# Second layer's product as two side by side, and GpSimd's four steps spread over VectorE's turn

## The chip, the core and the metric

One core of one Trainium2 chip runs the whole program. The metric is the time of one execution on the device in microseconds. The engines are TensorE (PE, with its weight loads as PEld), VectorE (DVE), ScalarE (ACT), GpSimd (POOL) and SyncE (SP), which here only issues DMAs. They run their own instruction streams and wait for each other by counting semaphores, all written out by hand.

## The reference

Two layers. The first is a graph convolution on 8x8 windows (x is 16x48x32x32, so 256 windows of 64 nodes), the second a convolutional LSTM that scans the 32 rows forward and backward.

```python
y = affine(conv1x1(x, fc1_w, fc1_b), fc1_s, fc1_t)
nodes = windows(y)                              # 256 windows, 64 nodes, 48 channels
idx = knn_idx(nodes, 9)                         # 9 nearest nodes, on normalized channels
feat = concat([x_i, x_j - x_i])                 # 96 channels per edge
h = gelu((feat @ ew.T + eb) * es + et)          # 96 channels
h = max over the 9 neighbours
x1 = affine(conv1x1(h, fc2_w, fc2_b), fc2_s, fc2_t) + x       # 48 channels
# then the scan over the rows of x1, both ways
gates = conv1d(concat([x1_row, h]), w_mid) + b; i, f, g, o = split(gates)
c = sigmoid(f) * c + sigmoid(i) * tanh(g); h = sigmoid(o) * tanh(c)
out = relu(batchnorm(w_proj @ [h_forward, h_backward])) + x1
```

The change lies around the line that makes x1.

## The kernel before

The program has three stages: a start (first layer's product, norms, splits), the window stage, and the scan.

The window stage takes 32 groups of 8 windows (512 nodes, `GN`; half of it, 256, is `HG`), one per turn, in a software pipeline: `turn(j, b)` of each engine lists its steps, with `nth(j, b, k)` for the group that lies k turns ahead or behind. Turns 2 to 23 run in a loop of two turns with register addresses; the first two and the last eight are unrolled. In a turn, for group g:

- VectorE: four maxima over neighbours (L1151, 0 to 3), between them for group g+1 the two halves of `one_hot` (L1136) and for group g+3 the top-k search in two parts (MAX8 at L1119, index search at L1127), at the end `self_max` (L1143). Order: maxima 0, one_hot 0, MAX8, maxima 1, one_hot 1, index search, maxima 2, maxima 3, self_max.
- TensorE: `gather` 0 to 3 (L607, eight matmuls each), and between them edges_rest (L578) and own (L592) of g+1, edges (L568, L570) of g+2, `fc2` (L615) of g-1 behind gather 2, and `keys` (L555) of g+4 behind gather 3, which wait for the index search. Each gather releases one gelu.
- ScalarE: gelu 0, ab_low, self_gelu, gelu 1, `x1_high` (L827) of g-2, gelu 2, `fc2_out` (L821) of g-1, gelu 3, `ab_high` (L794) of g+2, which edges_rest waits for. Gelu t+2 needs maxima t, as two buffers alternate.
- GpSimd: waits for both one_hots of the turn, then `x1_low` (L1026) of g-2, then `residual` (L1021) of g-1.
- SyncE: loads and stores of the turn in order: y_hl, xres (L314), store of the indices, two stores of x1 (L339), keys, spread of the indices.

x1 of a group is `side` (fc2's product, scaled and shifted) plus `xres` (x). For the scan it is split into a high part (fp32r, on partitions 64 to 111 of `xh`, by `x1_high`) and the rest (x1 minus the high part, on partitions 0 to 47, by `x1_low`). All of `side`, `xres` and `x1t` lie on partitions 64 to 111, with 512 columns. The first scan steps run beside the last of these steps; GpSimd's `h_parts` (L1047, L1049) split the scan's state.

The lines of the two products that the prediction compares, fc2 (L615) and the projection in the scan (L706):

```python
pe.matmul(p_out[HALF:TOP, :], w2_sb[:, :], hmax[:, b], start=True, stop=True)
# project: for q in range(2):
mm = pe.matmul(p_y[b][HALF * q:HALF * q + HALF, :], wp_sb[:, :], hp[:, b, q],
               start=True, stop=True)
```

Of the kernel before, what the change touches and what calls it, by code (L numbers as in the profile page):

```python
# [14 lines left out]
F32 = mybir.dt.float32  # L15
# [39 lines left out]
def build(nc, xs, xrow, w1, ones_sel, col1, jcol, wedge, edge_scale, edge_shift, ident9, w2, col2,  # L55
# [8 lines left out]
    with ExitStack() as ctx:  # L64
# [29 lines left out]
        with ExitStack() as sx:  # L94
            a = sb_in(sx)
            wl_raw = a("wl_raw", [P, 3, 2, 2, TAPS, TOP], F32)
            wl_head = a("wl_head", [P, 2, 2, 2, TAPS, TOP], F32R)
            x1t = a("x1t", [P, 2, GN], F32)
# [9 lines left out]
        with ExitStack() as s01:  # L108
            a = sb_in(s01)
            jcol_sb = a("jcol_sb", [P, 1], F32)  # L110
            we_hi = a("we_hi", [P, 3, O], F32R)
            we_lo = a("we_lo", [P, 3, O], F32R)
            w2_sb = a("w2_sb", [O, C], F32)
            col2_sb = a("col2_sb", [P, 3], F32)
            t2 = a("t2", [P, 2], F32)

            with ExitStack() as s1:
                a = sb_in(s1)
                y_hl = a("y_hl", [P, 2, GN], F32R)
# [12 lines left out]
                side = a("side", [P, GN], F32)  # L132
                xres = a("xres", [P, 2, GN], F32)
# [43 lines left out]
        def gate_banks(k, d):  # L177
# [12 lines left out]
            self_mm self_gel z_done gelus maxed self_maxed fc2_done z2_ready x1_sum x1_hi x1_split  # L190
# [53 lines left out]
        def by_row(t):  # L244
            return t.rearrange("c (h r w) -> c h r w", h=2, w=W)
# [10 lines left out]
        def _(sp):  # L256
# [52 lines left out]
            def load_xres(g, b, n):  # L309

                if later(g, 2):
                    sp.wait_ge(S["x1_sum"], g - 1)
                wr, p = place(g)
                sp.dma_start(xres[HALF:TOP, b], xrow[:, reg(wr * PAIRS + p, 0, 1)].rearrange("c o n -> c (o n)")) \  # L314
                    .then_inc(S[f"xres_loaded{b}"], 16)
# [17 lines left out]
            def store_x1(g, b, n):  # L333
# [3 lines left out]
                for h in range(2):  # L337
                    dst = x1_d[reg(wr * WS, 0, WS), :, reg(p, h * PAIRS, 1)]
                    sp.dma_start(dst.rearrange("r c o w -> c (r o) w"),  # L339
                                 x1t[HALF:TOP, b].rearrange("c (h r w) -> c h r w", h=2, w=W)[:, h]) \  # L340
# [173 lines left out]
        def _(pe):  # L514
# [96 lines left out]
            def fc2(g, b, n):  # L611
# [3 lines left out]
                pe.matmul(p_out[HALF:TOP, :], w2_sb[:, :], hmax[:, b], start=True, stop=True) \  # L615
                    .then_inc(S["fc2_done"], 1)
# [145 lines left out]
        def _(act):  # L762
# [54 lines left out]
            def fc2_out(g, b, n):  # L817
                act.wait_ge(S["fc2_done"], g + 1)
                if later(g):
                    act.wait_ge(S["x1_sum"], g)  # L820
                act.activation(side[HALF:TOP], p_out[HALF:TOP, :], ACT.Identity, bias=t2[HALF:TOP, 1:2],  # L821
                               scale=col2_sb[HALF:TOP, 1:2]).then_inc(S["z2_ready"], 1)
# [103 lines left out]
        def _(pool):  # L926
# [5 lines left out]
            pool.wait_ge(S["pads_set"], 3)  # L932
            pool.memset(inv_hl[:].bitcast(F32), 0.0).then_inc(S["pads_set"], 1)
# [62 lines left out]
            def scan_weights(part):  # L996
# [5 lines left out]
                pool.wait_ge(S["x1_sum"], GROUPS - 6 + part)  # L1002
# [25 lines left out]

            def turn(j, b):
                if exists(nth(j, b, 1)[0]):  # L1030
                    pool.wait_ge(S["onehots"], nth(j, b, 2)[0] * 2)
                for k, stage in ((-2, x1_low), (-1, residual)):
                    if exists(nth(j, b, k)[0]):
                        stage(*nth(j, b, k))
                if isinstance(j, int) and GROUPS - 6 <= nth(j, b, 0)[0] < GROUPS - 4:
                    scan_weights(nth(j, b, 0)[0] - (GROUPS - 6))

# [15 lines left out]
            x1_low(GROUPS - 2, 0, GROUPS // 2 - 1)  # L1053
            h_parts(0, 0)
            residual(GROUPS - 1, 1, GROUPS // 2 - 1)
            h_parts(0, 1)
            h_parts(1, 0)
            h_parts(1, 1)
            x1_low(GROUPS - 1, 1, GROUPS // 2 - 1)
# [9 lines left out]
        def _(dve):  # L1069
# [132 lines left out]
            dve.tensor_tensor(t2[HALF:TOP, 0:1], col2_sb[HALF:TOP, 0:1], col2_sb[HALF:TOP, 1:2], ALU.mult) \  # L1202
                .then_inc(S["t2_ready"], 1)
            dve.wait_ge(S["t2_ready"], 1)
            dve.tensor_tensor(t2[HALF:TOP, 1:2], t2[HALF:TOP, 0:1], col2_sb[HALF:TOP, 2:3], ALU.add) \
# [178 lines left out]
```

## Time and profile before

| | us |
|---|---|
| median of 3 runs (lowest, highest) | 663.52 (662.24, 664.86) |
| profiled execution, in all | 665.82 |
| its span from first to last instruction | 664.0 |

| engine | busy us | share | instructions |
|---|---|---|---|
| PE | 587.6 | 88% | 3340 |
| VectorE | 509.7 | 77% | 970 |
| ScalarE | 434.2 | 65% | 607 |
| GpSimd | 230.8 | 35% | 233 |

The chain that ended last is for 60% TensorE and for 15% VectorE. The mean granted clock of TensorE is 0.948. A timeline row has the start in us from the start of the span, the duration, the engine, the line, the operation, output and input with their shapes, and the count of merged instructions; "idle before" names what ended the idle time. Ends of matmuls are modelled, and the recorded span of a VectorE instruction overlaps the next by a little.

### The profile page before, as it was taken

Reading aid. Unit: us, or ns where it says so; the run is one execution under the profiler, and the core shown is the slowest. Engines: PE = TensorE matmul, PEld = TensorE weight load, DVE = VectorE, ACT = ScalarE, POOL = GpSimd, SP = SyncE. Lnnn points to the kernel's source line nnn. Section 1 sums busy time; section 2 is a strip of 40 time slices with the busy share of each in tenths; the row PEclk is TensorE's granted clock in tenths of the full one; section 3 lists DMA queues with packets and bytes.
Section 4 is the critical chain, followed back from the end, with each engine's and each line's share of the span. In section 5 each row is a group of like instructions: output and inputs, shape, how many; then the busy total and the mean of one; then the engine's idle time right before and its main releaser. Section 6 shows DMA issues by size and latency. Waiting matters only on the chain.

```text
span 664.0 us, 12344 instructions
## 1 busy us (share of the span) xinstructions
PE 587.6 (88%) x3340; PEld 336.4 (51%) x3340; DVE 509.7 (77%) x970; ACT 434.2 (65%) x607; POOL 230.8 (35%) x233
## 2 busy tenths in 40 slices
PE   5946699999999999948988899999999999989970
PEld 1212455555555555524554556666666555555530
DVE  2688699999999999964999666666767666755676
ACT  3723278888888888845895655565565565545555
POOL 2650022222222222220935544444444343333310
PEclk9969599999999999987999899999999999989995
DMA  8847755555655655595441222222112222286616
GB/s 224 261 116 207 196 127 131 138 136 137 134 137 136 137 137 136 135 181 130 106 103 25 48 61 50 49 50 49 47 32 57 80 62 70 77 164 122 145 57 190
DMA packets 99556, 75.99 MB, mean 114 GB/s; under 512 B 52098, under 2 KB 81284, under 8 KB 99188
## 3 DMA queue, kind: packets, MB, share of 16 engines
q1 hardware_dynamic: 98756, 71.94, 44.6%
q10 hardware_dynamic: 768, 3.67, 2.1%
q8 instruction: 15, 0.25, 0.2%
q14 instruction: 17, 0.14, 0.1%
HBM read 49.08 MB, written 22.15 MB: 107 GB/s over the span
## 4 chain that ended last, share of the span: by engine, by line
PE 60%; DVE 15%; DMA 8%; issue 7%; SPq 5%; ACT 5%; POOL 0%; ACTq 0%; DVEq 0%; POOLq 0%
PE pz L607 14%; PE pz L695 8%; PE pz L674 7%; PE pz L689 5%; PE p_edge L695 4%; PE p_out L615 4%; DVE hmax L1151 4%; PE p_edge L674 3%; DMA y_d<-y 3%; PE p_edge L689 2%; PE p_edge L568 2%; PE p_edge L578 2%; PE p_edge L570 2%; DVE onehot L1136 2%; DMA ht<-xh 2%
## 5 line engine op out<-in xcount | busy, mean ns | idle before, releaser
L1151 DVE TENSOR_REDUCE hmax<-gel 96x128 f32<-96x1024 f32 x128 | 153.6, 1204 | 23.7 <-ACT gel L814 23.6
L814 ACT ACTIVATE gel<-pz 96x1024 f32<-96x1024 f32 x128 | 130.7, 1022 | 49.1 <-PE pz L607 43.5
L1026 POOL TENSOR_TENSOR xh<-x1t,xh 48x512 f32 (+1 forms) x32 | 40.7, 1272 | 159.1 <-DVE onehot L1136 156.5
L1047 POOL CAST ht<-h 48x512 fp32r<-48x512 f32 x62 | 37.5, 605 | 154.6 <-DVE h L1257 154.6
L695 PE MATMUL pz<-ht,w_xh 128*112 128x512 f32 x258 | 73.0, 419 | 5.9 <-DMA ht<-xh 5.9
L1049 POOL TENSOR_TENSOR ht<-h,ht 48x512 fp32r<-48x512 f32 x62 | 73.4, 1185 | 5.0
L674 PE MATMUL pz<-xh,w_xh 128*112 128x512 f32 (+1 forms) x258 | 70.3, 410 | 0.3 <-DVE w_xh L1161 0.3
L607 PE MATMUL pz<-onehot,ab_hi 64*96 64x512 f32 x256 | 60.9, 472 | 2.7 <-ACT gel L814 2.5
L695 PEld LDWEIGHTS pz<-ht,w_xh 128*112 128x112 f32 x258 | 42.6, 178 | 33.1 <-issue 20.3
L875 ACT ACTIVATE pz<-c 48x512 f32<-48x512 f32 x43 | 25.7, 597 | 48.2 <-DVE c L1250 48.2
L674 PEld LDWEIGHTS pz<-xh,w_xh 128*112 128x112 f32 x258 | 46.7, 181 | 17.3 <-issue 0.7
L1257 DVE SCALAR_TENSOR_TENSOR h<-tgo,pz 48x512 f32<-48x512 f32 x43 | 29.7, 690 | 30.2 <-ACT pz L875 30.2
L1239 DVE SCALAR_TENSOR_TENSOR cu<-pz,c 48x512 f32<-48x512 f32 x43 | 29.9, 694 | 28.2 <-ACT pz L865 28.1
L1021 POOL TENSOR_TENSOR x1t<-side,xres 48x512 f32<-48x512 f32 x32 | 42.4, 1324 | 26.0 <-ACT side L821 23.7
L607 PE MATMUL pz<-onehot,ab_lo 64*96 64x512 f32 x256 | 51.3, 395 | 0.0
L607 PE MATMUL pz<-ident,ab_lo 64*96 64x512 f32 x256 | 51.1, 395 | 0.0
L607 PE MATMUL pz<-ident,ab_hi 64*96 64x512 f32 x256 | 51.0, 394 | 0.0
L1136 DVE TENSOR_SCALAR onehot<-ib,jcol_sb 128x1024 fp32r<-128x1024 uint16 x64 | 48.1, 752 | 0.6 <-DMA ib<-idx_d 0.6
L568 PE MATMUL p_edge<-we_hi,y_hl 97*128 97x192 f32 x128 | 33.6, 299 | 11.1 <-DMA y_hl<-y_d 11.1
L865 ACT ACTIVATE pz<-pz 112x512 f32<-112x512 f32 x43 | 24.7, 574 | 27.6 <-PE pz L695 27.3
L607 PEld LDWEIGHTS pz<-onehot,ab_hi 64*96 64x96 f32 x256 | 20.8, 158 | 41.4 <-issue 33.4
L881 ACT ACTIVATE he<-h 48x512 fp32r<-48x512 f32 x62 | 39.1, 631 | 1.5
(141 smaller groups left out, 1221.0 us busy)
## 6 DMA issues: line engine op xcount, KB each, us to landing
ib<-idx_d SPq DMA_DIRECT2D x64, 256.0 KB, 4.2
y_d<-y SPq DMA_DIRECT2D x32, 192.0 KB, 3.2
y_hl<-y_d SPq DMA_DIRECT2D x32, 192.0 KB, 3.9
hist_d<-h SPq DMA_DIRECT2D x62, 96.0 KB, 1.9
hp<-hist_d SPq DMA_DIRECT2D x30, 192.0 KB, 2.7
kr<-xn_d SPq DMA_DIRECT2D x32, 98.0 KB
xn_d<-x_in SPq DMA_DIRECT2D x32, 96.0 KB, 2.3
kl<-xn_d SPq DMA_DIRECT2D x32, 96.0 KB
```

Of the source, the lines that this page charges most:

```text
L568: pe.matmul(o, lhs, we_hi[0:O + 1, 0:2].rearrange("p a o -> p (a o)"), start=(t % 2 == 0), stop=False, skip_group_check=True)
L607: mm = pe.matmul(pz[0:O, 2 * (t % 2) + s, :], part[rows, b, t, which], moving[rows], start=(n == 0), stop=(n == 3))
L674: pe.matmul(gate_banks(k, d)[m][0:TOP, :], w_xh[:, 0, d, m, t], rhs, start=(t == 0), stop=False)
L689: pe.matmul(gate_banks(k, d)[m][0:TOP, :], w_e[rows, d, m, t], moving(src, rows, t), start=False, stop=False)
L695: mm = pe.matmul(gate_banks(k, d)[m][0:TOP, :], w_xh[:, 1, d, m, t], moving(ht, slice(0, P), t), start=False, stop=(t == TAPS - 1))
L814: act.activation(gel[:, t % 2], pz[0:O, 2 * (t % 2):2 * (t % 2) + 2, :], ACT.Gelu) \
L881: act.activation(h_slots(he, HALF, d), h2[0:C, d].rearrange("p (b w) -> p b w", w=W), ACT.Copy) \
L1021: pool.tensor_tensor(x1t[HALF:TOP, b], side[HALF:TOP], xres[HALF:TOP, b], ALU.add) \
L1026: pool.tensor_tensor(slots(0, g), by_row(x1t[HALF:TOP, b]), slots(HALF, g).bitcast(F32), ALU.subtract).then_inc(S["x1_split"], 1)
L1049: pool.tensor_tensor(h_slots(ht, HALF, d), columns(h2[0:C, d]), h_slots(ht, 0, d).bitcast(F32), ALU.subtract).then_inc(S["h_lo"], 1)
L1136: dve.tensor_scalar(onehot[:, b, 2 * half:2 * half + 2], ib[:, b, 2 * half:2 * half + 2], jcol_sb[:, 0:1], None, ALU.is_equal).then_inc(S[ ...
L1151: dve.tensor_reduce(dst, gel[:, t % 2].rearrange("p w (r c k) -> p w r c k", r=WS, k=KN), AX_X, ALU.max).then_inc(S["maxed"], 1)
```

## The change

The second layer's product is written as two products of 256 columns, one to the output rows 0 to 47 and one to the rows 64 to 111 of `p_out`. `side`, `xres` and `x1t` then hold the first half of a group's columns on partitions 0 to 47 and the second half on 64 to 111, with 256 columns. `fc2_out` and `residual` work on 112 partitions and 256 columns; `xres` is loaded by two DMAs; partitions 32 to 63 of it are set to zero once at the start. `x1_high` becomes two copies. The rest becomes three steps on GpSimd: a cast of the first half to fp32r into a new tile `x1c` (so that both inputs of the subtraction lie on the same partitions), the rest of the first half, and the rest of the second half. GpSimd's order in a turn: cast of g-2 after the previous turn's `self_max`, first rest of g-2 after one_hot 0, after one_hot 1 the sum of g-1 and the second rest of g-2.

```diff
-                pe.matmul(p_out[HALF:TOP, :], w2_sb[:, :], hmax[:, b], start=True, stop=True) \
-                    .then_inc(S["fc2_done"], 1)
+                for h in range(2):
+                    mm = pe.matmul(p_out[HALF * h:HALF * h + C, 0:HG], w2_sb[:, :], hmax[:, b, HG * h:HG * h + HG],
+                                   start=True, stop=True, skip_group_check=True)
+                mm.then_inc(S["fc2_done"], 1)
...
+                for h in range(2):
+                    sp.dma_start(xres[HALF * h:HALF * h + C, b],
+                                 xrow[:, reg(wr * PAIRS + p, 0, 1), HG * h:HG * h + HG].rearrange("c o n -> c (o n)")) \
+                        .then_inc(S[f"xres_loaded{b}"], 16)
...
+                act.activation(side[0:TOP], p_out[0:TOP, 0:HG], ACT.Identity, bias=t2[0:TOP, 1:2],
+                               scale=col2_sb[0:TOP, 1:2]).then_inc(S["z2_ready"], 1)
...
-                act.activation(slots(HALF, g), by_row(x1t[HALF:TOP, b]), ACT.Copy).then_inc(S["x1_hi"], 1)
+                act.activation(slots(HALF, g)[:, 0], by_row(x1t[0:C, b]), ACT.Copy)
+                act.activation(slots(HALF, g)[:, 1], by_row(x1t[HALF:TOP, b]), ACT.Copy).then_inc(S["x1_hi"], 1)
...
+            pool.memset(xres[32:HALF], 0.0).then_inc(S["gap_set"], 1)
+            pool.wait_ge(S["gap_set"], 1)
...
             def residual(g, b, n):
                 pool.wait_ge(S["z2_ready"], g + 1)
-                pool.wait_ge(S[f"xres_loaded{b}"], n * 16 + 16)
+                pool.wait_ge(S[f"xres_loaded{b}"], n * 32 + 32)
                 if later(n):
                     pool.wait_ge(S[f"x1_stored{b}"], n * 32)
-                pool.tensor_tensor(x1t[HALF:TOP, b], side[HALF:TOP], xres[HALF:TOP, b], ALU.add) \
+                if later(g):
+                    pool.wait_ge(S["x1_half"], g)
+                pool.tensor_tensor(x1t[0:TOP, b], side[0:TOP], xres[0:TOP, b], ALU.add) \
                     .then_inc(S["x1_sum"], 1)
 
-            def x1_low(g, b, n):
+            def x1_cast(g, b, n):
+                pool.wait_ge(S["x1_sum"], g + 1)
+                if later(g):
+                    pool.wait_ge(S["x1_split"], g)
+                if exists(g + 2):
+                    pool.wait_ge(S["self_maxed"], g + 2)
+                passed(pool, "pool_passed")
+                pool.tensor_copy(x1c[0:C], x1t[0:C, b]).then_inc(S["x1_cast"], 1)
+
+            def x1_low_first(g, b, n):
+                pool.wait_ge(S["x1_cast"], g + 1)
+                pool.tensor_tensor(slots(0, g)[:, 0], by_row(x1t[0:C, b]), by_row(x1c[0:C]).bitcast(F32),
+                                   ALU.subtract).then_inc(S["x1_half"], 1)
+
+            def x1_low_second(g, b, n):
                 pool.wait_ge(S["x1_hi"], g + 1)
-                pool.tensor_tensor(slots(0, g), by_row(x1t[HALF:TOP, b]), slots(HALF, g).bitcast(F32),
+                pool.wait_ge(S["x1_half"], g + 1)
+                if exists(g + 1):
+                    pool.wait_ge(S["x1_sum"], g + 2)
+                pool.tensor_tensor(slots(0, g)[:, 1], by_row(x1t[HALF:TOP, b]), slots(HALF, g)[:, 1].bitcast(F32),
                                    ALU.subtract).then_inc(S["x1_split"], 1)
 
             def turn(j, b):
+                def on(k, stage):
+                    if exists(nth(j, b, k)[0]):
+                        stage(*nth(j, b, k))
+
+                on(-2, x1_cast)
+                if exists(nth(j, b, 1)[0]):
+                    pool.wait_ge(S["onehots"], nth(j, b, 1)[0] * 2 + 1)
+                on(-2, x1_low_first)
                 if exists(nth(j, b, 1)[0]):
                     pool.wait_ge(S["onehots"], nth(j, b, 2)[0] * 2)
-                for k, stage in ((-2, x1_low), (-1, residual)):
-                    if exists(nth(j, b, k)[0]):
-                        stage(*nth(j, b, k))
+                on(-1, residual)
+                on(-2, x1_low_second)
```

The scaling of the scan's weights on GpSimd waits for `x1_split` instead of `x1_sum`, and the calls behind the last turn follow the same order, with waits between GpSimd's own steps.

## Rows read from the trace of the kernel before

**Rows 1.** Busy time by stretch: window, length, busy of each engine, PE clock, DMA share.
```profile
145.00:219.00 74.00, 73.41 (x576) 43.09 (x574) 71.20 (x170) 65.87 (x82) 22.27 (x18) 1.00 0.58 136
285.00:310.00 25.00, 13.80 (x94) 7.70 (x90) 10.22 (x26) 9.49 (x12) 4.66 (x4) 0.73 0.81 148
```

**Rows 2.** Timeline of VectorE: maxima 0 of turns 2 and 24, one turn, last self_max.
```profile
99.04 1.21 DVE L1151 TENSOR_REDUCE hmax<-gel 96x128 f32<-96x1024 f32 x1
...
263.99 1.22 DVE L1151 TENSOR_REDUCE hmax<-gel 96x128 f32<-96x1024 f32 x1
265.12 0.74 DVE L1136 TENSOR_SCALAR onehot<-ib,jcol_sb 128x1024 fp32r<-128x1024 uint16 x1
...
267.44 0.74 DVE L1136 TENSOR_SCALAR onehot<-ib,jcol_sb 128x1024 fp32r<-128x1024 uint16 x1
...
268.76 0.22 DVE L1127 FIND_INDEX8 idx<-val,p_keys 128x8 uint16<-128x64 f32 x1
268.90 1.19 DVE L1151 TENSOR_REDUCE hmax<-gel 96x128 f32<-96x1024 f32 x1
270.28 1.22 DVE L1151 TENSOR_REDUCE hmax<-gel 96x128 f32<-96x1024 f32 x1 [0.18 <-ACT gel L814]
271.61 0.69 DVE L1143 TENSOR_TENSOR hmax<-hmax,selfg 96x512 f32<-96x512 f32 x1
272.21 1.21 DVE L1151 TENSOR_REDUCE hmax<-gel 96x128 f32<-96x1024 f32 x1
...
280.46 1.21 DVE L1151 TENSOR_REDUCE hmax<-gel 96x128 f32<-96x1024 f32 x1
...
361.63 1.30 DVE L1143 TENSOR_TENSOR hmax<-hmax,selfg 96x512 f32<-96x512 f32 x1
```

**Rows 3.** Timeline of TensorE: the same turn, fc2 of turn 25, one projection.
```profile
267.02 1.06 PE L615 MATMUL p_out<-hmax,w_sb 96*48 96x512 f32 x2
268.01 0.48 PE L607 MATMUL pz<-onehot,ab_hi 64*96 64x512 f32 x2
...
269.11 0.69 PE L555 MATMUL p_keys<-kr,kl 128*64 128x64 f32 x16
...
270.50 0.40 PE L607 MATMUL pz<-ident,ab_lo 64*96 64x512 f32 x2
271.00 0.62 PE L578 MATMUL p_edge<-ab_hi,minus 128*128 128x384 f32 x2
...
304.66 1.94 PE L615 MATMUL p_out<-hmax,w_sb 96*48 96x512 f32 x2
...
524.45 1.08 PE L706 MATMUL p_out<-hp,wp_sb 96*64 96x512 f32 x4
```

**Rows 4.** Timeline of ScalarE: gelu 0 of two turns, and the turn between.
```profile
262.84 1.02 ACT L814 ACTIVATE gel<-pz 96x1024 f32<-96x1024 f32 x1
...
267.13 1.02 ACT L814 ACTIVATE gel<-pz 96x1024 f32<-96x1024 f32 x1 [0.46 <-PE pz L607]
268.18 0.77 ACT L821 ACTIVATE side<-p_out,t,col_sb 48x512 f32<-48x512 f32 x1
269.23 1.02 ACT L814 ACTIVATE gel<-pz 96x1024 f32<-96x1024 f32 x1 [0.27 <-PE pz L607]
270.14 0.80 ACT L794 ACTIVATE ab_hi<-p_edge 128x768 fp32r<-128x768 f32 x1
271.01 1.02 ACT L814 ACTIVATE gel<-pz 96x1024 f32<-96x1024 f32 x1
```

**Rows 5.** Timeline of GpSimd: the same turn, and the rest at the stage's end.
```profile
268.89 1.20 POOL L1026 TENSOR_TENSOR xh<-x1t,xh 48x512 f32 x1 [5.85 <-DVE onehot L1136]
270.16 1.28 POOL L1021 TENSOR_TENSOR x1t<-side,xres 48x512 f32<-48x512 f32 x1
...
361.18 1.21 POOL L1026 TENSOR_TENSOR xh<-x1t,xh 48x512 fp32r<-48x512 f32 x1 [0.75 <-ACT xh L827]
```

**Rows 6.** Timeline of SyncE's issues in the same turn.
```profile
266.82 0.33 SPq L314 DMA_DIRECT2D xres<-xrow  x1
```

More of the change, by code:

```diff
@@ L97, in build @@
             wl_head = a("wl_head", [P, 2, 2, 2, TAPS, TOP], F32R)
-            x1t = a("x1t", [P, 2, GN], F32)
+            x1t = a("x1t", [P, 2, HG], F32)
+            x1c = a("x1c", [P, HG], F32R)
         x1r = sb("x1r", [P, H // 2, B * W], F32)
@@ L131, in build @@
                 kr = a("kr", [P, 2, GN], F32)
-                side = a("side", [P, GN], F32)
-                xres = a("xres", [P, 2, GN], F32)
+                side = a("side", [P, HG], F32)
+                xres = a("xres", [P, 2, HG], F32)
                 ab_hi = a("ab_hi", [P, 2, Q, 2, O], F32R)
@@ L189, in build @@
             topk_parts topk_done idx_stored0 idx_stored1 idx_here onehots edge_mm edge_rest ab_high ab_low
-            self_mm self_gel z_done gelus maxed self_maxed fc2_done z2_ready x1_sum x1_hi x1_split
+            self_mm self_gel z_done gelus maxed self_maxed fc2_done z2_ready x1_sum x1_hi x1_cast x1_half x1_split gap_set
             x1_stored0 x1_stored1 sp_passed dve_passed pool_passed
@@ L244, in by_row @@
         def by_row(t):
-            return t.rearrange("c (h r w) -> c h r w", h=2, w=W)
+            return t.rearrange("c (r w) -> c r w", w=W)
         def h_slots(t, first, d):
@@ L313, in load_xres @@
                 wr, p = place(g)
-                sp.dma_start(xres[HALF:TOP, b], xrow[:, reg(wr * PAIRS + p, 0, 1)].rearrange("c o n -> c (o n)")) \
-                    .then_inc(S[f"xres_loaded{b}"], 16)
+                for h in range(2):
+                    sp.dma_start(xres[HALF * h:HALF * h + C, b],
+                                 xrow[:, reg(wr * PAIRS + p, 0, 1), HG * h:HG * h + HG].rearrange("c o n -> c (o n)")) \
+                        .then_inc(S[f"xres_loaded{b}"], 16)
             def store_idx(g, b, n):
@@ L339, in store_x1 @@
                     sp.dma_start(dst.rearrange("r c o w -> c (r o) w"),
-                                 x1t[HALF:TOP, b].rearrange("c (h r w) -> c h r w", h=2, w=W)[:, h]) \
+                                 by_row(x1t[HALF * h:HALF * h + C, b])) \
                         .then_inc(S[f"x1_stored{b}"], 16)
@@ L1000, in scaled @@
                     pool.wait_ge(S["wl_scaled"], n)
-                pool.wait_ge(S["x1_sum"], GROUPS - 6 + part)
+                pool.wait_ge(S["x1_split"], GROUPS - 7 + part)
                 if part == 0:
@@ L1035, in turn, with last_x1 @@
+                on(-2, x1_low_second)
                 if isinstance(j, int) and GROUPS - 6 <= nth(j, b, 0)[0] < GROUPS - 4:
                     scan_weights(nth(j, b, 0)[0] - (GROUPS - 6))
+            def last_x1(g, b):
+                x1_cast(g, b, g // 2)
+                x1_low_first(g, b, g // 2)
+                x1_low_second(g, b, g // 2)
             scan_state()
@@ L1052, in _ @@
             turns(pool, turn)
-            x1_low(GROUPS - 2, 0, GROUPS // 2 - 1)
+            x1_cast(GROUPS - 2, 0, GROUPS // 2 - 1)
+            x1_low_first(GROUPS - 2, 0, GROUPS // 2 - 1)
+            pool.wait_ge(S["x1_half"], GROUPS - 1)
             h_parts(0, 0)
+            pool.wait_ge(S["h_lo"], 1)
             residual(GROUPS - 1, 1, GROUPS // 2 - 1)
+            x1_low_second(GROUPS - 2, 0, GROUPS // 2 - 1)
+            pool.wait_ge(S["x1_split"], GROUPS - 1)
             h_parts(0, 1)
@@ L1058, in _ @@
             h_parts(1, 1)
-            x1_low(GROUPS - 1, 1, GROUPS // 2 - 1)
+            pool.wait_ge(S["h_lo"], 4)
+            last_x1(GROUPS - 1, 1)
+            pool.wait_ge(S["x1_split"], GROUPS)
             with pool.Fori(1, H // 2 - 1) as j:
@@ L1201, in _ @@
             dve.wait_ge(S["consts1"], 8 * 16)
-            dve.tensor_tensor(t2[HALF:TOP, 0:1], col2_sb[HALF:TOP, 0:1], col2_sb[HALF:TOP, 1:2], ALU.mult) \
+            dve.tensor_tensor(t2[0:TOP, 0:1], col2_sb[0:TOP, 0:1], col2_sb[0:TOP, 1:2], ALU.mult) \
                 .then_inc(S["t2_ready"], 1)
             dve.wait_ge(S["t2_ready"], 1)
-            dve.tensor_tensor(t2[HALF:TOP, 1:2], t2[HALF:TOP, 0:1], col2_sb[HALF:TOP, 2:3], ALU.add) \
+            dve.tensor_tensor(t2[0:TOP, 1:2], t2[0:TOP, 0:1], col2_sb[0:TOP, 2:3], ALU.add) \
                 .then_inc(S["t2_ready"], 1)
```

2 lines of the change are left out of this document (removed).

## The prediction

> **What bounds the kernel now.** I read the page first, then the table of stretches, then the timeline of one turn engine by engine, and last the waits of each engine. The stage that the change touches runs from 82 to 363 us; in its steady part TensorE is busy 73.41 of 74 us, VectorE 71.20, ScalarE 65.87, GpSimd 22.27 [rows 1]. Three engines near full mean that the shares decide nothing: the turn has to be followed as a loop. A turn is the distance between two first maxima of VectorE; from turn 2 to turn 24 there are 22 turns of (280.46 - 99.04)/22 = 8.246 us [rows 2].
>
> Two loops lie close together. Loop A: gelu 3 ends at 269.23 + 1.02 = 270.25, then ab_high, 270.14 to 270.94, then edges_rest at 271.00, and from there TensorE works without a gap through own, gather 1, edges, gather 2, fc2 and gather 3, whose end releases the next gelu 3 [rows 3, 4]. fc2 lies in it with 268.01 - 267.02 = 0.99 us [rows 3]. VectorE sees this loop as a wait: its maxima 2 ends at 270.09, and as its instructions normally begin some 0.09 before the recorded end of the one ahead (265.12 against 263.99 + 1.22), maxima 3 could begin at 270.01; it begins at 270.28, 0.03 after gelu 3. So VectorE loses 0.27 a turn there [rows 2, 4].
>
> Loop C does not contain fc2: the index search ends at 268.98 on VectorE, keys start at 269.11 on TensorE, gather 0 behind them ends at 270.50 + 0.40 = 270.90, gelu 0 runs 271.01 to 272.03, and VectorE's first maxima starts at 272.21, from which VectorE runs without a stall to the next index search [rows 2 to 4]. The slack of this loop is what lies between gelu 0 and the first maxima beyond the 0.03 that such a hand-over takes: 272.21 - 272.03 - 0.03 = 0.15 in this turn and 263.99 - 263.86 - 0.03 = 0.10 in the one before [rows 2, 4]. The two kinds of turn alternate.
>
> **Part 1, the product.** fc2 becomes two products of 256 columns on output rows 0 to 47 and 64 to 111. This kernel has the same pattern already: the projection issues two products with 96 rows to the two halves of the output rows, 512 columns each, and its four matmuls span 1.08 us, against 1.06 for the two matmuls of today's one fc2 [rows 3]. So the two halves run beside each other, and fc2 shrinks with its columns. Bounds for the time that it takes of TensorE: 0.50 (half) to 0.99 (not beside each other at all, the same columns in sequence). I take 0.57, near the lower end because the projection's row is the same form, plus a little for what does not scale. It frees 0.42 in loop A. Worth that much it is not: loop C gives only 0.15 and 0.10, mean 0.125, and VectorE alone 0.27. So from turn 2 to turn 24 the gain is 22 x 0.125 = 2.75 us, and any fc2 of 0.84 or shorter gives it. What is late next is gelu 0, behind the index search, the keys and gather 0.
>
> The static turns that follow, 24, 26 and 27, take part with about 0.2 each; I add 0.6 for these three. In turn 25 the matmuls run at a granted clock of 0.73 on the mean of that stretch, behind the loads of the scan's weights, and fc2 takes 1.94 us there [rows 1, 3]; it is on the chain that ended last, and half of it saves about 0.9. The loads themselves are issued as before and hide nothing of this.
>
> **Part 2, ScalarE.** The scaled copy `fc2_out` keeps its columns' price but has 256 instead of 512: 0.77 [rows 4] becomes somewhere between 0.39 and 0.77, and I take 0.56, nearer to the middle as a fixed part is likely. `x1_high` turns from one copy into two of half the size: between nothing more (if columns alone count) and 0.77 more (a whole `fc2_out`, the nearest row); I take 0.2, as the columns stay the same. It stands ahead of gelu 2, which today idles 0.46 waiting for TensorE [rows 4]; that covers it. What goes beyond 0.46, at most 0.31, would delay gelu 2, which ends at 268.15 where maxima 2 begins only at 268.90 [rows 2, 4]. Cost zero at both ends.
>
> **Part 3, GpSimd.** Today a rest (1.20) and a sum (1.28), both begun after the second one_hot of the turn; the sum ends at 271.44, only 0.17 before self_max on VectorE [rows 2, 5]. After it: cast, first rest, sum over 112 rows, second rest, each with 256 columns. No record has just this form; the bounds are half of today's sum, 0.64, and all of it, 1.28, and I take 0.7, near the half, as the number of columns is what halves. The cast reads one input instead of two, so at most about 0.64; I take 0.35. In the loop GpSimd begins 0.71 after the one_hot that it waits for (268.18 to 268.89) [rows 2, 5], the price of its sequencer. With t = 0 at the first maxima: cast from about 0.3 to 0.65, at worst 0.95, and one_hot 0 begins at 265.12 - 263.99 = 1.13; first rest from 1.87 + 0.7 = 2.57 to 3.3, and one_hot 1 begins at 3.45; sum when `fc2_out` is ready, from about 4.9 to 5.6; second rest to at most 7.0, and self_max begins at 271.61 - 263.99 - 0.27 = 7.35 [rows 2]. So none meets an instruction of VectorE that it could delay, with margins of 0.15 to 0.3. Added waits: behind GpSimd's wait for the previous self_max only its own four steps queue; behind the wait for one_hot 0 the first rest, whose readers come a scan later. VectorE and TensorE wait for none of these in the loop (own of the next turn needs `fc2_out`, which is earlier). Cost zero, bounds 0 to 0.3 a turn.
>
> **Part 4, queues and ends.** SyncE issues one more load of xres a turn, 0.33 like the present one, which is out at 267.15; the next in the queue, the store of the indices, waits for the index search until 268.98 anyway [rows 2, 6]. So nothing, and without that room 0.33 on a path (indices to one_hot) that is needed two turns later. The extra memset lies in the start, where GpSimd waits for a load: nothing. At the end of the stage, self_max of turn 31 takes 1.30 instead of 0.69 because GpSimd's rest (1.21, from 361.18) runs at that time [rows 2, 5]; VectorE's first scan step follows it directly. With the first rest and the sum earlier, this falls away: 0.6. Around turns 26 and 27 the weight scaling on GpSimd moves too and collides with VectorE a little otherwise: 0, bounds -0.5 to +0.5. The scan is not changed.
>
> Sum: 2.75 + 0.6 + 0.9 + 0.6 = 4.85, taken as 4.8. The profiled execution has a span of 664.0 and 665.82 in all, 2.3 above the median 663.52 of the runs; I subtract from the median: 658.7, a span of 659.2.
>
> **The rivals.** (a) VectorE becomes the bound: if gelu 0 also moves up (ab_high is earlier, and gelu 0 begins only 0.07 after it today [rows 4]), the turn loses the whole 0.27: 22 x 0.27 = 5.9 instead of 2.75, time 655.5. Against it: gelu 0 follows the end of gather 0 by 0.11, and that is tied to the index search. (b) The two halves do not overlap in TensorE, or the freed 0.42 only lengthens TensorE's wait ahead of the keys because loop C has no slack after all: only the end and a piece of turn 25 are left, 0.6 to 1, time 662.7. For it: the slack of 0.10 to 0.15 is of the size of a hand-over that I may have read too short. (c) Slower: the first rest meets one_hot 1, or the second meets self_max. Place: t = 3.45 and 7.35. Price: a self_max that met a GpSimd rest took 0.6 longer [rows 2, 5]; say 0.4 a turn less the 0.125, so 22 x 0.275 = 6, less 1.5 of the ends: 668. It decides once the first rest takes longer than 0.88, or GpSimd begins more than 0.9 after one_hot 0. Today's order keeps clear of both, and the margins of the new one are small; but shorter steps and two fences by waits speak against.
> The Trainium skill, "SBUF — State Buffer", on the shared port pair, says that VectorE and GpSimd hold one pair as an exclusive lock and the loser blocks for the whole instruction; by it a meeting that blocks for a whole step of 0.7 in every turn would give 22 x (0.7 - 0.125) = 12.7 more, less 1.5, so 674.7 as an estimate. The trace agrees with the lock at the end of the stage, 1.30 against 0.69, and shows maxima that keep their 1.19 to 1.22 beside GpSimd [rows 2, 5].
>
> **How the numbers follow.** Forecast 0.56, (a) 0.08, (b) 0.23, (c) 0.13. The range goes from 655.0, below (a), to 665.0, above (b) and the small cases of (c). A measurement of this kernel tells about 0.5% from no change, 3.3 us, so 660.2 is the border. Faster: the forecast less its weak end, and (a), 0.61. Same: (b) and that weak end, 0.26. Slower: 0.13.
>
> **What would show it.** Turns of about 8.12 us; no idle time of VectorE ahead of maxima 3, and instead a short one ahead of the first maxima, ended by gelu 0; TensorE waiting longer for the index search ahead of the keys; four matmuls of fc2 that together span about 0.65; the first rest over before one_hot 1; one_hot at 0.74 and self_max at 0.69 throughout, the last one too. The prediction is wrong if one_hot or self_max grow in the loop, if the fc2 matmuls still span 1.06, or if the turn stays at 8.25 with VectorE waiting at another place.

## The result, and the profile after

The changed kernel takes 661.07 us on the median of 20 runs against 662.54 for the kernel before in the same series; the ratio is 0.9953 with an interval of 0.993 to 0.9976, so 3.1 us (1.6 to 4.6) are gained. This ratio leaves out four runs of the changed kernel, of 664.2 to 668.05 us, which count as slow, and none of the kernel before; over all 20 runs of each the means, 661.02 and 662.92, differ by only 1.9. The forecast was 658.7, a gain of 4.8. By the bound of 0.5% set ahead the result is just inside "same", to which the forecast had given 0.26, against 0.61 for "faster".

The table of stretches after, with the columns of [rows 1]; the steady part now has TensorE at 70.82 of 74 us and GpSimd at 28.91, and turn 25 has the same low clock as before:

```profile
145.00:219.00 74.00, 70.82 (x603) 43.79 (x601) 72.05 (x173) 66.03 (x91) 28.91 (x37) 1.00 0.59 137
285.00:310.00 25.00, 15.41 (x98) 9.38 (x96) 12.05 (x28) 10.93 (x16) 4.08 (x6) 0.73 0.75 154
```

The timeline of VectorE after: maxima 0 of turns 2 and 24 (the first row and the last but one), between them two turns, and the last self_max, as in [rows 2]:

```profile
98.50 1.22 DVE L1198 TENSOR_REDUCE hmax<-gel 96x128 f32<-96x1024 f32 x1 [0.17 <-ACT gel L819]
...
259.94 0.69 DVE L1190 TENSOR_TENSOR hmax<-hmax,selfg 96x512 f32<-96x512 f32 x1
260.86 1.22 DVE L1198 TENSOR_REDUCE hmax<-gel 96x128 f32<-96x1024 f32 x1 [0.23 <-ACT gel L819]
...
264.30 0.74 DVE L1183 TENSOR_SCALAR onehot<-ib,jcol_sb 128x1024 fp32r<-128x1024 uint16 x1
...
265.76 2.32 DVE L1198 TENSOR_REDUCE hmax<-gel 96x128 f32<-96x1024 f32 x2
268.20 0.69 DVE L1190 TENSOR_TENSOR hmax<-hmax,selfg 96x512 f32<-96x512 f32 x1
268.86 1.22 DVE L1198 TENSOR_REDUCE hmax<-gel 96x128 f32<-96x1024 f32 x1
...
276.81 1.21 DVE L1198 TENSOR_REDUCE hmax<-gel 96x128 f32<-96x1024 f32 x1
...
356.11 0.69 DVE L1190 TENSOR_TENSOR hmax<-hmax,selfg 96x512 f32<-96x512 f32 x1
```

From turn 2 to turn 24, maxima 0 to maxima 0, a turn takes (276.81 - 98.50)/22 = 8.105 us; from the self_max of turn 1 to that of turn 23, which is used for all kernels below, it is 8.116, against 8.246 before. Maxima 2 and 3 now stand as one row of 2.32: the wait ahead of maxima 3 (0.18 in [rows 2]) is gone. In its place VectorE waits ahead of maxima 0 for gelu 0, in every second turn only: 260.86 with 0.23, and none at 268.86. So the turns alternate between 8.21 and 8.01. The last self_max takes 0.69 instead of 1.30.

TensorE, ScalarE and GpSimd in these turns, from their timelines:

```profile
255.61 0.64 PE L619 MATMUL p_out<-hmax,w_sb 96*48 96x256 f32 x4
...
257.64 0.69 PE L558 MATMUL p_keys<-kr,kl 128*64 128x64 f32 x16 [0.29 <-DVE idx L1174]
258.43 0.47 PE L610 MATMUL pz<-onehot,ab_hi 64*96 64x512 f32 x2
...
265.90 0.69 PE L558 MATMUL p_keys<-kr,kl 128*64 128x64 f32 x16 [0.34 <-DVE idx L1174]
266.51 0.47 PE L610 MATMUL pz<-onehot,ab_hi 64*96 64x512 f32 x2
...
299.31 1.09 PE L619 MATMUL p_out<-hmax,w_sb 96*48 96x256 f32 x4
```

```profile
256.77 0.57 ACT L826 ACTIVATE side<-p_out,t,col_sb 112x256 f32<-112x256 f32 x1
...
259.71 1.02 ACT L819 ACTIVATE gel<-pz 96x1024 f32<-96x1024 f32 x1 [0.59 <-PE pz L610]
...
262.86 0.43 ACT L832 ACTIVATE xh<-x1t 48x256 f32 x1
263.30 0.43 ACT L833 ACTIVATE xh<-x1t 48x256 f32 x1
263.93 1.02 ACT L819 ACTIVATE gel<-pz 96x1024 f32<-96x1024 f32 x1 [0.20 <-PE pz L610]
```

```profile
260.79 0.39 POOL L1041 CAST x1c<-x1t 48x256 fp32r<-48x256 f32 x1 [1.27 <-DVE hmax L1190]
263.20 1.07 POOL L1045 TENSOR_TENSOR xh<-x1t,x1c 48x256 f32 x1 [2.02 <-DVE onehot L1183]
265.86 0.73 POOL L1031 TENSOR_TENSOR x1t<-side,xres 112x256 f32<-112x256 f32 x1 [1.59 <-ACT side L826]
267.12 0.70 POOL L1053 TENSOR_TENSOR xh<-x1t,xh 48x256 f32 x1 [0.52 <-POOL x1t L1031]
```

The four matmul records of the second layer's product span 0.64 (before 1.06 for two [rows 3]), and TensorE itself now waits 0.29 and 0.34 for the index search ahead of the keys. Gather 0 begins 0.79 after the keys in the long turn and 0.61 in the short one. gelu 2 keeps 0.20 of its wait for TensorE behind the two copies of x1.

Two stretches cannot be compared from one pair of traces. From the self_max of turn 24 to that of turn 25, behind the loads of the scan's weights, the kernel before took 22.59 us and the changed one 20.64. The start of the scan went the other way: the state of step 3 in the first direction comes 7.20 us after the one ahead of it, before 5.18. The experiments show which of the two belongs to the change.

### The profile page after: what moved, and what is told of

Same layout as the page of the kernel before. It is cut to its first block, busy times and chain, and to the rows that moved or that the text cites. A ratio compares the mean times of both kernels' runs of the same rounds, so it can differ in the third digit from the quotient of the medians.

```text
span 661.7 us, 12838 instructions
## 1 busy us (share of the span) xinstructions
PE 581.0 (88%) x3404; PEld 340.8 (51%) x3404; DVE 508.2 (77%) x970; ACT 432.7 (65%) x639; POOL 253.6 (38%) x298
## 4 chain that ended last, share of the span: by engine, by line
PE 46%; DVE 21%; issue 10%; DMA 8%; ACT 7%; SPq 6%; DVEq 1%; POOL 1%; ACTq 0%; POOLq 0%
PE pz L700 9%; PE pz L610 7%; PE pz L679 7%; DVE onehot L1183 5%; PE pz L694 5%; PE p_edge L700 4%; ACT gel L819 4%; PE p_edge L679 4%; DVE hmax L1198 3%; DVE idx L1174 3%; DMA y_d<-y 3%; PE p_edge L694 2%; PE p_keys L558 2%; DVE val L1166 2%; DMA y_hl<-y_d 2%
## 5 line engine op out<-in xcount | busy, mean ns | idle before, releaser
L1198 DVE TENSOR_REDUCE hmax<-gel 96x128 f32<-96x1024 f32 x128 | 151.7, 1204 | 19.8 <-ACT gel L819 19.7
L700 PE MATMUL pz<-ht,w_xh 128*112 128x512 f32 x258 | 74.8, 427 | 6.5 <-DMA ht<-xh 6.5
L1031 POOL TENSOR_TENSOR x1t<-side,xres 112x256 f32<-112x256 f32 x32 | 24.5, 766 | 65.4 <-ACT side L826 62.9
L1045 POOL TENSOR_TENSOR xh<-x1t,x1c 48x256 f32 (+1 forms) x32 | 34.6, 1080 | 39.0 <-DVE onehot L1183 38.2
L694 PE MATMUL pz<-ht,w_e 48*112 48x512 f32 x123 | 38.6, 420 | 1.5 <-ACT he L887 0.6
```

The costliest lines, as they stand in the source:

```text
L694: pe.matmul(gate_banks(k, d)[m][0:TOP, :], w_e[rows, d, m, t], moving(src, rows, t), start=False, stop=False)
L700: mm = pe.matmul(gate_banks(k, d)[m][0:TOP, :], w_xh[:, 1, d, m, t], moving(ht, slice(0, P), t), start=False, stop=(t == TAPS - 1))
L1045: pool.tensor_tensor(slots(0, g)[:, 0], by_row(x1t[0:C, b]), by_row(x1c[0:C]).bitcast(F32), ALU.subtract).then_inc(S["x1_half"], 1)
L1198: dve.tensor_reduce(dst, gel[:, t % 2].rearrange("p w (r c k) -> p w r c k", r=WS, k=KN), AX_X, ALU.max).then_inc(S["maxed"], 1)
```

## The experiments

All turns below are means of 22 turns from the self_max of turn 1 to that of turn 23, which are the turns 2 to 23 of the loop, read from each kernel's own trace. "Scan wait" is the distance between the two states just named. Ratios are to the kernel before, run beside the kernel in the same series.

**Is the product's length the gain?** Both half products issued twice:

```diff
-                for h in range(2):
+                for h in (0, 1, 0, 1):
                     mm = pe.matmul(p_out[HALF * h:HALF * h + C, 0:HG], w2_sb[:, :], ...)
```

> The changed kernel with both half products issued twice, so that the second layer's product takes TensorE as long as before the change (span about 1.07 us instead of 0.64). Theory: the product's length in the loop over gelu 3 and ab_high is the whole gain of the window stage; the turns go back to 8.24 us and VectorE waits 0.2 ahead of maxima 3 again; time up by about 3 us against the changed kernel. Rival: the gain comes from GpSimd's new places; then the turns stay at 8.11.

```profile
258.14 1.07 PE L619 MATMUL p_out<-hmax,w_sb 96*48 96x256 f32 x8
...
261.40 1.22 DVE L1198 TENSOR_REDUCE hmax<-gel 96x128 f32<-96x1024 f32 x1 [0.20 <-ACT gel L819]
```

The turn is 8.249, that of the kernel before, and the wait of 0.20 ahead of maxima 3 is back. The time is 663.85 us, ratio to the kernel before 1.0024 (0.9998 to 1.0051). So the length of the product on TensorE is what the loop of turns gains, and GpSimd's new order gains nothing there by itself.

**Does GpSimd's spread matter?** All its steps behind one_hot 1:

```diff
-                on(-2, x1_cast)
-                if exists(nth(j, b, 1)[0]):
-                    pool.wait_ge(S["onehots"], nth(j, b, 1)[0] * 2 + 1)
-                on(-2, x1_low_first)
                 if exists(nth(j, b, 1)[0]):
                     pool.wait_ge(S["onehots"], nth(j, b, 2)[0] * 2)
+                on(-2, x1_cast)
+                on(-2, x1_low_first)
```

> The changed kernel with GpSimd's cast and first rest no longer after self_max and one_hot 0, but together with the sum and the second rest after one_hot 1. Theory: the spread keeps GpSimd off VectorE's two-input and fast instructions; without it the second rest runs into self_max, which grows from 0.69 to 0.8 to 1.3 us, and the turn from 8.11 to 8.2 to 8.6; time up by 2 to 10 us. Rival: the place does not matter, since the sum of the four steps is below the room after one_hot 1; self_max stays 0.69, turns stay 8.11.

```profile
259.11 0.69 DVE L1188 TENSOR_TENSOR hmax<-hmax,selfg 96x512 f32<-96x512 f32 x1
```

```profile
259.21 1.15 POOL L1053 TENSOR_TENSOR xh<-x1t,xh 48x256 f32 x1 [0.43 <-POOL x1t L1031]
```

The two do meet, but it is GpSimd that pays: self_max begins 0.10 earlier and stays 0.69, and the second rest takes 1.15 instead of 0.70 (1.06 to 1.15 in the other turns, once 0.88). The turn is 8.118, so in the loop the spread is worth nothing. In turns 28 to 31 the four distances are 9.53, 8.34, 9.24 and 8.94, together 36.05, against 34.57 in a second trace of the changed kernel (8.18, 8.61, 9.07, 8.71): there the spread is worth 1.5 us. The time, 661.71 us, has a ratio of 0.9979 (0.9945 to 1.0013) and alone could not tell.

**What bounds the turn now?** First the product cut further, to 128 of 256 columns in the loop:

```diff
+                n = HG if isinstance(g, int) else HG // 2
                 for h in range(2):
-                    mm = pe.matmul(p_out[HALF * h:HALF * h + C, 0:HG], w2_sb[:, :], hmax[:, b, HG * h:HG * h + HG], ...)
+                    mm = pe.matmul(p_out[HALF * h:HALF * h + C, 0:n], w2_sb[:, :], hmax[:, b, HG * h:HG * h + n], ...)
```

> The changed kernel with the second layer's products cut to 128 of 256 columns each in the loop of turns (the other columns are not computed), so the product's span falls from 0.64 to about 0.43 us. Theory: the loop over index search, keys, gather 0 and gelu 0 bounds the turn now, so nothing is gained: turns stay at 8.10 to 8.13. Rival: the loop over gelu 3, ab_high and the product is still the bound; turns fall by the 0.2 that the product is shorter, to 7.9.

```profile
264.39 0.42 PE L620 MATMUL p_out<-hmax,w_sb 96*48 96x128 f32 x4
...
266.50 0.69 PE L558 MATMUL p_keys<-kr,kl 128*64 128x64 f32 x16 [0.58 <-DVE idx L1175]
```

The product is 0.22 shorter, the wait ahead of the keys grows from 0.34 to 0.58, and the turn is 8.104: next to nothing gained. Then the keys, which lie in the other loop:

```diff
-                for w in range(WIN):
+                for w in range(WIN if isinstance(g, int) else WIN // 2):
```

> The changed kernel with the keys of only four of the eight windows of a group in the loop of turns (the others keep old values), so the keys on TensorE take about 0.4 instead of 0.69 us. Theory: they lie in the loop that bounds the turn, so the turn falls from 8.116 until VectorE is the bound, to 7.95 to 8.0. Rival: VectorE is the bound already; turns stay at 8.11.

```profile
259.46 0.45 PE L558 MATMUL p_keys<-kr,kl 128*64 128x64 f32 x8 [0.46 <-DVE idx L1174]
260.16 0.16 PEld L610 LDWEIGHTS pz<-onehot,ab_hi 64*96 64x96 f32 x2 [0.39 <-ACT gel L819]
...
267.64 0.45 PE L558 MATMUL p_keys<-kr,kl 128*64 128x64 f32 x8 [0.35 <-DVE idx L1174]
```

The turn falls to 8.059, a third to a half of what was expected. The keys are 0.24 shorter, and gather 0 begins 0.38 after them in one kind of turn, but still 0.67 to 0.71 in the other (here 260.16 - 259.46, up to the weight load). Something other than the keys holds gather 0 there. The row names a gelu, but the one that gather 0 waits for, gelu 2, ended at 258.39 in this turn, long before. TensorE's loop has two turns per pass, so its return to the start was the suspect; four turns per pass:

```diff
-            turns(pe, turn)
+            for b in range(2):
+                turn(0, b)
+            with pe.Fori(0, 5) as i:
+                for n in range(2):
+                    for b in range(2):
+                        turn(i * 2 + (n + 1), b)
+            for j in range(GROUPS // 2 - 5, GROUPS // 2):
+                for b in range(2):
+                    turn(j, b)
```

> The changed kernel with TensorE's loop holding four turns per pass instead of two; what it computes, and the other engines, stay. In the changed kernel the turns alternate between 8.01 and 8.22 us; in the long one gather 0 begins 0.73 to 0.78 us after the keys, in the short one 0.62, and with half the keys 0.67 and 0.38. Theory: the extra time is TensorE's way back to the start of its loop, which it can no longer run ahead of, since it waits at the keys; with four turns per pass only each fourth turn is long, and the mean turn falls from 8.116 to about 8.06. Rival: the alternation is between the two buffers of a turn; then it stays 8.01 and 8.22 and the mean 8.116.

```profile
223.48 0.69 PE L558 MATMUL p_keys<-kr,kl 128*64 128x64 f32 x16 [0.29 <-DVE idx L1182]
224.24 0.48 PE L610 MATMUL pz<-onehot,ab_hi 64*96 64x512 f32 x2
...
231.71 0.69 PE L558 MATMUL p_keys<-kr,kl 128*64 128x64 f32 x16 [0.34 <-DVE idx L1182]
232.32 0.47 PE L610 MATMUL pz<-onehot,ab_hi 64*96 64x512 f32 x2
```

The distance from keys to gather 0 is now 0.61 or 0.62 in three turns and 0.76 to 0.78 in the fourth (above 0.76, then 0.61), so the late gather 0 belongs to the loop's end. The turns go 8.0, 8.1, 8.0, 8.23 and their mean is 8.085, between the forecast 8.06 and the 8.116 of the rival: the way back costs about 0.13 in a long turn, but a difference of 0.1 between the two kinds stays without it, and what makes it is not shown. The time, 661.94 us, ratio 0.9993 (0.9962 to 1.0024), doesn't resolve so small a step.

**Where is the rest of the gain?** SyncE's queue at the scan's start, first of the changed kernel and then of the kernel before, from the timelines of SyncE; then the GpSimd steps that it waits for, in the same order:

```profile
373.49 0.33 SPq L441 DMA_DIRECT2D hist_d<-h  x1
378.13 0.33 SPq L470 DMA_DIRECT2D wp_sb<-wp  x1
...
380.24 0.55 SPq L416 DMA_DIRECT2D ht<-xh  x1
```

```profile
379.27 0.33 SPq L438 DMA_DIRECT2D hist_d<-h  x1
382.64 0.33 SPq L467 DMA_DIRECT2D wp_sb<-wp  x1
...
385.08 0.55 SPq L413 DMA_DIRECT2D ht<-xh  x1
```

```profile
376.00 0.39 POOL L1041 CAST x1c<-x1t 48x256 fp32r<-48x256 f32 x1 [0.19 <-POOL ht L1089]
376.48 0.73 POOL L1045 TENSOR_TENSOR xh<-x1t,x1c 48x256 fp32r<-48x256 f32 x1
377.35 0.69 POOL L1053 TENSOR_TENSOR xh<-x1t,xh 48x256 fp32r<-48x256 f32 x1
```

```profile
381.36 1.20 POOL L1026 TENSOR_TENSOR xh<-x1t,xh 48x512 fp32r<-48x512 f32 x1
```

SyncE waits for the last rest of group 31 (`x1_split`) before it loads the constants of the last stage, and the load of the scan's next `ht` stands behind those. From the start of its last store of a state to that of the first constant SyncE takes 378.13 - 373.49 = 4.64 us, before 3.37: one subtraction of 1.20 has become three steps that take 2.04 from 376.00 to 378.04, and the first constant follows 0.09 behind the last of them (0.08 before). TensorE then waits for that load:

```profile
382.21 2.31 PE L700 MATMUL pz<-ht,w_xh 128*112 128x512 f32 x5 [1.83 <-DMA ht<-xh]
```

To test it, the wait and the four loads go to scan steps 4 and 5, one load after the other loads of each direction; SyncE's steps 2 to 5 are written out for that:

```diff
-            sp.wait_ge(S["x1_split"], GROUPS)
-            sp.dma_start(wp_sb[:], wp).then_inc(S["consts2"], 16)
...
-            with sp.Fori(1, H // 4 - 1) as j:
+            for s in range(2, 6):
+                if s == 4:
+                    sp.wait_ge(S["x1_split"], GROUPS)
+                for d in range(2):
+                    load_third(s + 1, d)
+                    load_twins(s + 2, d, s % 2)
+                    if s >= 4:
+                        dst, src = late.pop(0)
+                        sp.dma_start(dst[:], src).then_inc(S["consts2"], 16)
+                    store_h(s, d)
+            with sp.Fori(3, H // 4 - 1) as j:
```

> The changed kernel, with SyncE's wait for the last rest of group 31 and the four loads of constants behind it moved from ahead of scan step 2 to scan steps 4 and 5, one load in each gap. Theory: the changed kernel gave back 2 to 3 us at the start of the scan, because three GpSimd steps of group 31 now stand ahead of SyncE's queue where there was one; in its trace the state of step 3 in the first direction comes 7.20 us after the one ahead of it, against 5.18 before. If so that distance falls to 3.8 to 4.4 and the time is 2.5 to 3.5 us below the changed kernel. Rival: the scan is longer because TensorE's clock is lower there in that one execution; then the distance stays above 5 and the time is that of the changed kernel within 1 us.

> The kernel before with the same move of SyncE's wait and loads, and nothing else. Theory: the wait cost the kernel before too, but less; the distance of 5.18 us falls to 3.8 to 4.4 and the time by about 1 us. Rival: no difference, as the queue was not late there; the distance stays.

The two states of the scan wait, from VectorE's timeline, for the changed kernel and for the changed kernel with late loads:

```profile
380.79 0.69 DVE L1304 SCALAR_TENSOR_TENSOR h<-tgo,p_edge 48x512 f32<-48x512 f32 x1 [0.66 <-ACT p_edge L881]
387.99 0.69 DVE L1304 SCALAR_TENSOR_TENSOR h<-tgo,pz 48x512 f32<-48x512 f32 x1 [0.86 <-ACT pz L881]
```

```profile
384.80 0.69 DVE L1310 SCALAR_TENSOR_TENSOR h<-tgo,p_edge 48x512 f32<-48x512 f32 x1 [0.66 <-ACT p_edge L887]
389.22 0.69 DVE L1310 SCALAR_TENSOR_TENSOR h<-tgo,pz 48x512 f32<-48x512 f32 x1 [0.85 <-ACT pz L887]
```

The scan wait falls from 7.20 to 4.42, and in the kernel before from 5.18 to 4.31. So SyncE's wait and the loads behind it lengthened this stretch in both; how much either of the two does alone is not separated. The times say less: 659.45 us, ratio 0.9954 (0.9928 to 0.9979), for the changed kernel with late loads, the same ratio as without; and 0.9998 (0.9969 to 1.0026) for the kernel before with them. A gain of 0.9 us fits that interval, the expected 2.5 to 3.5 us of the first is not confirmed by it.

**Which numbers belong to the change, and which to one execution?** The changed kernel once more:

> The changed kernel itself once more, beside the others of this call. Theory: its window loop is fixed (22 turns of 8.116 us on the mean), while the stretch behind the weight loads in turn 25 (20.64 us in its first trace, 22.59 before) and the start of the scan (36.72 us for the first eight states after the first one, 34.07 before) move by 1 to 2 us from one execution to the next. Then the loop is 8.11 to 8.13 again, the start of the scan nearer to 34.8, and the time 0.3 to 0.6% below the kernel before. Rival: both numbers are properties of the change; then they come out within 0.2 us of the first trace.

The loop is 8.118 again, the last self_max 0.69 again. The scan wait is 6.63; over the seven traces in which this part of the program is the same it lies between 5.82 and 7.20, with 6.63 in the middle. Two things are mixed in it, the wait for the load and TensorE's clock. The stretch between the two states, with the columns of [rows 1], in the kernel before, in the changed kernel (first trace) and in the one with the doubled product:

```profile
386.65:391.83 5.18, 4.68 (x21) 3.09 (x22) 2.78 (x5) 2.40 (x4) 1.79 (x2) 1.00 0.28 70
```

```profile
380.79:387.99 7.20, 5.78 (x20) 3.79 (x21) 2.78 (x5) 2.40 (x4) 1.79 (x2) 0.76 0.28 71
```

```profile
385.03:391.11 6.08, 4.69 (x21) 3.09 (x22) 2.77 (x5) 2.40 (x4) 1.78 (x2) 1.00 0.26 66
```

Where the granted clock is 1.00, its upper level of 2.4 GHz, as in the kernel before, the scan wait is 5.82 to 6.08 (three traces: doubled product, unspread, product cut to 128 columns). That is 0.64 to 0.90 more than 5.18, about the 0.84 by which the three GpSimd steps are longer than the one subtraction. In the other four traces the stretch has a mean granted clock of 0.74 to 0.76, so a part of it at the lower level (1.2 GHz), and the scan wait is 6.63 to 7.20; in the first trace the clock is 1.00 from 372 to 380 us, then 0.80 and 0.77 in the next two stretches of 4 us, around the 1.83 in which TensorE waits for the load, and 1.00 again. Why it falls in some traces and not in others is not shown, and as the kernel before has one trace, neither is whether it can happen there. Over the first eight distances between states, which also hold what lies ahead of this stretch, the seven traces take 34.73 to 36.72 us, 35.26 in the middle, against 34.07.

Whole executions of the changed kernel show a lower mean granted clock too: 0.944 over 12 runs, beside 0.949 over 32 of the kernel before in the same series. In the first series the doubled product and the kernel before with late loads have 0.948 and 0.947, the kernel before 0.947, and the two kernels with the short product 0.943 and 0.944. What this costs in time is not taken apart here.

The stretch of turn 25 takes 19.43 to 22.21 in nine traces with the short product (18.61 in a tenth, with ScalarE's order changed, the last run below), and 20.43, 21.26 and 22.59 in the three with the long one. So the 2 us of the first pair cannot be put down to the change. The means, 20.35 and 21.43, differ by about the forecast 0.9, but three traces against nine with this spread do not show it. The time is 659.99 us, ratio 0.9967 (0.9934 to 1.0), which agrees with the first series.

**Two tries for a faster version.** First, late loads and gates that keep GpSimd behind VectorE's weight steps in turns 29 to 31:

```diff
                 on(-2, x1_cast)
...
+                if steps:
+                    pool.wait_ge(S[steps[0][0]], steps[0][1])
                 on(-2, x1_low_first)
...
+                if steps:
+                    pool.wait_ge(S[steps[1][0]], steps[1][1])
                 on(-1, residual)
```

> The changed kernel with SyncE's late loads as in the first experiment, and in turns 29 to 31 GpSimd's first rest behind VectorE's first weight step of the turn, the sum and second rest behind its second, and the steps of group 30 behind the last self_max. Theory: in these turns GpSimd and VectorE hold each other up (turns 29 to 31 take 8.61, 9.08, 8.69 us, before 8.17, 8.92, 8.30), and the gates bring them back to about 8.2, 8.9, 8.3; time 0.5 to 1 us below the first experiment. Rival: VectorE is late there for its own work; then the turns stay and the time is that of the first experiment.

The scan wait is 4.27. Turns 29 to 31 take 8.59, 9.32 and 8.39, together 26.30 against 26.39 in the second trace of the changed kernel: the gates only move the delay from turn 31 to turn 30, and that theory falls. The time is 657.92 us, ratio 0.9949 (0.993 to 0.9969), beside 0.9967 (0.9934 to 1.0) for the changed kernel in the same series; the intervals overlap, so that the late loads make it faster is likely from the scan wait, but the times don't show it. Second, the same with TensorE's turns written out without any loop:

```diff
-            turns(pe, turn)
+            for b in range(2):
+                turn(0, b)
+            for j in range(1, GROUPS // 2):
+                for b in range(2):
+                    turn(j, b)
```

> The version with late loads and gates, and all turns of TensorE written out without a loop. Theory: all turns become short, 8.00 to 8.02 us, VectorE's own length; 22 x 0.11 = 2.4 us below the gated version, so about 0.991 of the kernel before. Rival: the longer stream of instructions costs more to fetch than the loop's end; turns of 8.1 or more, no gain.

Gather 0 follows the keys by 0.61 or 0.62 in every turn of the loop, but the turns are 8.10 and 8.18, mean 8.143, not 8.00: the theory of this run is wrong. All the same it is the fastest kernel here, 656.01 us, ratio 0.9901 (0.9866 to 0.9936); that the forecast 0.991 came out is luck, as the turns that should have given it did not get shorter. Its profiled span is 655.3, that of the gated one 656.1, so the traces don't show where 2 us more would come from; with six runs, and intervals that overlap, that it beats the gated version stays open. Both beat the kernel before.

**Why is the first rest slow?** It takes 1.07 us in the loop, the second 0.70. ScalarE's copies moved behind `fc2_out`:

```diff
                 gelu(g, 1)
-                on(-2, x1_high)
                 gelu(g, 2)
                 on(-1, fc2_out)
+                on(-2, x1_high)
```

> The changed kernel with ScalarE's two high copies of x1 behind the scaled copy of the product instead of ahead of gelu 2. In the loop GpSimd's first rest takes 1.07 us, the second 0.69, in the scan the first 0.73. Theory: the first rest is slow because ScalarE copies from the same tile at that time; away from it, it falls to about 0.73. Rival: VectorE's work at that time slows it; it stays at 1.07. The turn may get longer, as gelu 3 comes later; that is not the question here.

```profile
255.73 1.07 POOL L1045 TENSOR_TENSOR xh<-x1t,x1c 48x256 f32 x1 [1.72 <-DVE onehot L1183]
```

It stays at 1.07 with ScalarE's copies starting 2.4 us later (258.18), so they are not the cause. The rival, VectorE's work at that time, is not tested: the slow subtraction begins with maxima 1 (255.73 and 255.71 here, 263.20 and 263.18 in the changed kernel), but with all steps behind one_hot 1 it runs beside maxima 2 and takes 0.72 to 0.74 in the loop. The turn grows to 8.675, because the two copies now stand ahead of gelu 3: VectorE waits 0.62 for it ahead of maxima 3. The one run took 677.18 us.

## Why the prediction came out as it did

**Part 1, the product: cause and size right, the new bound only in every second turn.** Halves side by side took 0.64 as a span where about 0.65 was forecast, and the loop gave 22 x (8.246 - 8.116) = 2.86 us for 2.75. The doubled product shows that this length is the cause; the shorter one that no more is to be had from it. The span does not halve: with 128 columns each it is 0.42, so 128 columns cost 0.22, and by that an estimated 0.20 would be left without any columns. The Trainium skill, "TensorEngine Tiling (Array Packing)", Theoretical Speedup, gives up to a factor of two where a small dimension is at most 64. The trace stays below it: the 48 columns of weights here give 1.06 to 0.64 in span, a factor of 1.66. The new bound was foreseen as loop C in every turn, with slacks of 0.15 and 0.10; it was found in every second turn only. VectorE's stretch from maxima 0 to self_max fell by the whole wait (7.62 to 7.34: 271.61 - 263.99 and 268.20 - 260.86). In one kind of turn it is now VectorE alone, 8.01, as rival (a) had it for all; in the other gelu 0 is late, 8.21, partly by the end of TensorE's loop, which the prediction did not have. The mean came out right, its composition did not, so that the mean agrees to 0.005 us a turn is luck. Turns 24, 26 and 27 gave 0.31 and, by the second trace, 0.37 (8.25 + 8.35 to 7.95 + 8.28), together 0.68 for 0.6; in the first trace turns 26 and 27 took 8.43 and 8.35, 0.18 more than before.

**Turn 25: forecast 0.9, not to be separated.** The product there did fall from 1.94 to 1.09 (in the kernel before with late loads it took 1.39), but the stretch moves by more than that between executions.

**Part 2, ScalarE: no cost, as forecast.** `fc2_out` takes 0.57 (0.56 forecast) and the copies 0.43 each, together 0.86 where the one copy took 0.65, so 0.21 more (0.2 forecast); that stays within the wait ahead of gelu 2, of which 0.20 is left.

**Part 3, GpSimd in the loop: no cost, as forecast, but two terms and the rival were off.** The sum and the second rest took 0.73 and 0.70. The cast took 0.39 in 12 of the 22 turns and 0.94 or 0.95 in the other ten, where at most about 0.64 was forecast; the first rest took 1.07 instead of 0.7. By the prediction's own condition, a first rest longer than 0.88, rival (c) should have decided. It did not because GpSimd began 0.47 behind one_hot 0 (263.20 against 261.99 + 0.74) and not 0.71, so the rest ended 0.03 ahead of one_hot 1 (263.20 + 1.07 and 264.30). Two errors nearly cancelled, which is luck. One_hot kept 0.74. And rival (c) put the price of a meeting on VectorE, where the kernel with unspread steps puts it on GpSimd in the loop, since self_max starts first. The Trainium skill, "SBUF — State Buffer", on the shared port pair, gives the pair to whoever starts first. The trace agrees here, with 0.69 for the first and 1.15 for the second.

**Part 4, the ends: the last self_max right, the scan wrong.** The last self_max fell from 1.30 to 0.69 as forecast, and the first state follows its start by 3.62 instead of 4.22. In turns 28 to 31 the distances sum to 34.57 instead of 34.34; the prediction had no term for them, only bounds of 0.5 for the moved weight scaling around turns 26 and 27. The step that failed is "The scan is not changed", with the view that the readers of the rests come a scan later. The rest of group 31 has a reader at once: SyncE's queue waits for it, and the scan's own loads stand behind that wait. It cost 0.64 to 0.90 us where TensorE's clock is that of the kernel before, and 1.45 to 2.02 where the clock fell too.

Without turn 25 the measured terms give 2.86 + 0.68 + 0.61 - 0.23 = 3.92, less 0.64 to 0.90 for the scan 3.0 to 3.3, and 2.47 with the 1.45 of the trace in the middle; the forecast 0.9 for turn 25 would come on top. All of these lie within the measured 3.1 (1.6 to 4.6), so the times cannot tell them apart.

## What to carry to other kernels

When two engine loops lie close together, cost a shortening by the slack of the second loop, not by what is cut: here 0.42 us came off a product and 0.13 off the turn. When one step becomes three, look for everyone who waits for the last of them, at the edges of the stage too; a DMA queue that waits there holds up all transfers behind it. And to tell a real change of a fraction of a per cent from the scatter of an execution, compare stretches that repeat (means of 22 turns, which agree within 0.01 us between traces), not whole spans.

## What was not expected of the hardware

TensorE's loop has a visible end: gather 0 comes 0.73 to 0.79 us after the keys in the turn that closes a pass, and 0.61 or 0.62 in the others; with four turns per pass only each fourth is late, and without a loop none. Before the change the closing turn had mostly 0.69, the other 0.61 or 0.62, so the end showed there too, only less. That it grew because TensorE now waits for the index search just ahead is the likely reading, and not tested. And a meeting of GpSimd and VectorE costs the later one: 0.10 us of lead decided that GpSimd's rest took 1.15 and VectorE's self_max 0.69 in one kernel, where in the kernel before GpSimd's lead of 0.45 (361.18 against 361.63) gave 1.21 and 1.30 [rows 2, 5].
